# Expert numbers made with a PSUM operand, and key turns ahead of the value scans in the even quarters

### What is the reference?

```python
# x, ctx: (64, 256, 1024) f32; w, u: (1024,); W: (1024, 1024); gate_w: (8, 1024); A: (8, 16, 1024); B: (8, 1024, 16)
def wkv(w, u, k, v):                 # one recurrence per channel over 256 time steps
    def step(carry, kv_t):
        p, q, o = carry; kt, vt = kv_t
        no = maximum(o, u + kt); A = exp(o - no); E = exp(u + kt - no)
        y = (A * p + E * vt) / (A * q + E)
        no2 = maximum(w + o, kt); A2 = exp(w + o - no2); E2 = exp(kt - no2)
        return (A2 * p + E2 * vt, A2 * q + E2, no2), y
    ...

def ffn(x, W, gate_w, A, B):
    out = x @ W.T
    probs = softmax(x @ gate_w.T)
    topk_w, topk_idx = top_k(probs, 2)
    topk_w = topk_w / sum(topk_w)
    wmat = einsum('tk,tke->te', topk_w, one_hot(topk_idx, 8)) * 16.0
    h = einsum('th,erh->etr', x, A)
    return out + einsum('etr,eor->to', h * wmat.T[:, :, None], B)

x = x + wkv(w, u, layernorm(x), ctx)
x = x + ffn(layernorm(x), W, gate_w, A, B)
```

### Which lines change?

The conversion of the two expert numbers from unsigned integers to float was a `tensor_copy` from SBUF to SBUF. Now it is a `scalar_tensor_tensor` that multiplies by 1.0 and adds column 0 of `expert_ps`, a PSUM tile whose column 0 holds zero. And in quarters 0 and 2 the keys of the next quarter are now turned right behind `den`, ahead of the index search and the two scans of `ekv`, where before they were turned behind the second weight. Quarters 1 and 3 keep their order.

```diff
                     def expert_numbers():
                         if route:
                             wait(dve, S["index_ready"], ffn.count(2, j + 1))
-                            nc.vector.tensor_copy(rt[:, 0:2], top_i[:, 0:2]).then_inc(S["number_ready"], 1)
+                            nc.vector.scalar_tensor_tensor(rt[:, 0:2], top_i[:, 0:2], 1.0, expert_ps[:, 0:1].to_broadcast([P, 2]),
+                                                           ALU.mult, ALU.add).then_inc(S["number_ready"], 1)
...
                     n = s.count(PAIRS, q + 1)
-                    early = s.real and not ffn.real
+                    early = s.real and (not ffn.real or o == 0)
                     coming = (s, q + 1) if q < PAIRS - 1 else (s.ago(-1), 0)
```

### What does the profiler show before the change?

One profiled execution on the slowest core, in us unless ns is written; L12 is line 12 of the kernel. 1 busy time (PEld: TensorE's weight loads), 2 busy tenths in 40 slices (PEclk: granted clock), 3 DMA queues, 4 the chain that ended last, 5 costly groups with the idle time before them and its releaser, 6 DMA issues.

```text
span 2018.5 us, 40447 instructions
## 1 busy us (share of the span) xinstructions
PE 1896.5 (94%) x11738; PEld 1068.9 (53%) x11738; DVE 1897.9 (94%) x4280; ACT 1634.0 (81%) x3417; POOL 1426.0 (71%) x1353
## 2 busy tenths in 40 slices
PE   3199999999999999999999999999999999999999
PEld 2155555555555555555555555555555555555554
DVE  7899999999999989999999999999999999999982
ACT  5688888888888878888878888878888878888862
POOL 1677777777777767777767777767777767777760
PEclk9599999999999999999999999999999999999999
DMA  7456566556566656656656666656655655655621
GB/s 209 109 129 176 158 145 174 163 139 172 163 142 169 167 136 169 164 146 166 170 135 168 169 152 156 177 136 162 174 154 148 175 150 149 174 162 141 171 82 53
DMA packets 326201, 310.42 MB, mean 154 GB/s; under 512 B 159913, under 2 KB 292009, under 8 KB 325937
## 3 DMA queue, kind: packets, MB, share of 16 engines
q1 hardware_dynamic: 325936, 307.39, 58.7%
HBM read 139.50 MB, written 67.11 MB: 102 GB/s over the span
## 4 chain that ended last, share of the span: by engine, by line
DVE 63%; issue 18%; PE 11%; POOL 3%; ACT 1%; SPq 1%; DMA 1%; DVEq 0%; POOLq 0%
DVE q_ps L753 12%; DVE den L763 8%; DVE p_ps L753 7%; DVE past_sb L753 5%; DVE xb L778 5%; DVE xb L770 4%; DVE v_t L729 4%; DVE num L763 4%; DVE e_t L729 4%; POOL ek L367 3%; DVE x_parts L784 3%; PE out_ps L616 3%; PE out_ps L617 3%; PE out_ps L618 3%; DVE rt L809 2%
## 5 line engine op out<-in xcount | busy, mean ns | idle before, releaser
L616 PE MATMUL out_ps<-w_hi,x_parts 128*128 128x512 f16 x2048 | 778.6, 380 | 0.0
L617 PE MATMUL out_ps<-w_lo,x_parts 128*128 128x512 f16 x2048 | 778.2, 380 | 0.0
L618 PE MATMUL out_ps<-w_hi,x_parts 128*128 128x512 f16 x2048 | 778.1, 380 | 0.0
L367 POOL TENSOR_TENSOR ek<-e_t,grow 128x512 f32<-128x512 f32 x256 | 327.1, 1278 | 452.3 <-DVE e_t L729 452.3
L753 DVE TENSOR_TENSOR_SCAN q_ps<-own_ps,ek 128x255 f32<-128x255 f32 x512 | 325.2, 681 | 35.8 <-POOL ek L367 34.0
L375 POOL TENSOR_TENSOR ekv<-ek,v_t 128x512 f32<-128x512 f32 x256 | 326.4, 1275 | 30.6 <-DVE v_t L729 5.8
L395 POOL TENSOR_TENSOR y_t<-num,den 128x510 f32<-128x510 f32 x256 | 325.0, 1269 | 19.2 <-ACT den L495 9.4
L618 PEld LDWEIGHTS out_ps<-w_hi,x_parts 128*128 128x128 f16 x2048 | 200.8, 98 | 243.1 <-issue 2.7
L616 PEld LDWEIGHTS out_ps<-w_hi,x_parts 128*128 128x128 f16 x2048 | 204.3, 100 | 173.0 <-issue 1.9
L617 PEld LDWEIGHTS out_ps<-w_lo,x_parts 128*128 128x128 f16 x2048 | 200.9, 98 | 173.7 <-issue 1.9
L763 DVE SCALAR_TENSOR_TENSOR den<-ek,rho,q_ps 128x255 f32<-128x255 f32 x512 | 223.0, 477 | 5.0
(11 more groups left out here) (124 smaller groups left out, 3669.3 us busy)
## 6 DMA issues: line engine op xcount, KB each, us to landing
xb<-in_x_dram SPq DMA_DIRECT2D x128, 512.0 KB, 5.2
ctx_sb<-in_ctx_dram SPq DMA_DIRECT2D x256, 256.0 KB, 4.9
e_quad<-e_nat SPq DMA_DIRECT2D x1024, 64.0 KB, 2.0
out_dram<-xb SPq DMA_DIRECT2D x128, 512.0 KB, 3.3
xb<-in_L_ffn_W_dram SPq DMA_DIRECT2D x1, 2048.0 KB, 9.3
x_parts<-x_half SPq DMA_TRANSPOSE x128, 3.1
xn<-in_L_ffn_W_dram SPq DMA_DIRECT2D x1, 1024.0 KB, 11.4
x_parts<-in_L_ffn_W_dram SPq DMA_DIRECT2D x1, 1024.0 KB, 13.4
```

The source lines that it names most:

```text
L367: nc.gpsimd.tensor_tensor(ek[:, i], e_t[:, i], grow[:, 2 * q:2 * q + 2, :], ALU.mult).then_inc(S["ek_ready"], 1)
L616: nc.tensor.matmul(out_ps[o][:, :], x_hi[:, j, k, :], w_hi[:, k, at], start=(k == 0), stop=False)
L617: nc.tensor.matmul(out_ps[o][:, :], x_hi[:, j, k, :], w_lo[:, k, at], start=False, stop=False)
L618: nc.tensor.matmul(out_ps[o][:, :], x_lo[:, j, k, :], w_hi[:, k, at], start=False, stop=False)
```

### How long did it take before?

| what | value |
|---|---|
| median of three runs | 2020.77 us |
| the profiled execution | 2020.35 us, span 2018.5 us |
| TensorE busy, matmuls | 1896.5 us (94%) |
| VectorE busy | 1897.9 us (94%) |
| ScalarE busy | 1634.0 us (81%) |
| GpSimd busy | 1426.0 us (71%) |
| TensorE busy in the 500 us from 500 to 1000 | 489.36 us |
| VectorE busy in the same stretch | 485.14 us |

### What did the forecast say?

With VectorE earlier, TensorE's own work was taken as the bound, so only about 26 of its 29.5 us wait for `hw` would go: 2020.8 - 26 = about 1995 us, range 1988 to 2006.

### Did it help?

New time over old: 0.9822, so faster.

| | before | after |
|---|---|---|
| median of four runs, us | 2020.66 | 1985.15 (1981.15 to 1987.44) |
| ratio to before, 95% interval | 1 | 0.9822 (0.9803 to 0.9840) |
| the profiled execution: span, us | 2018.5 | 1979.3 |
| TensorE busy, us | 1896.5 | 1886.5 |
| VectorE busy, us | 1897.9 | 1820.6 |

The median before now holds a fourth run, of 2019.77 us. The kernel became 35.5 us faster by the medians. The two profiled executions differ by 39.2 us; the profiled execution after is the fastest of its four runs.

The account below looks back on a forecast made before the run.

Parts of the forecast that it names:

- the cast waits for GpSimd and a PSUM operand frees it: VectorE chain ending in `hw`: the SBUF-to-SBUF cast stands until GpSimd's instruction ends; a tiny PSUM-operand operation took 0.18 us.
- some 90 us of VectorE go: Casts of quarters 0 and 2: 1.14 + 0.28 = 1.42 us of VectorE saved per batch, over 64 batches.
- TensorE's own work becomes the bound: Once VectorE is earlier, TensorE's own work limits the kernel; most of VectorE's saving isn't on the path.
- TensorE wins about 26 us, its idle time of 29.5 us ahead of `hw` less a rest: TensorE's wait for `hw`, 29.5 us in 55 times, mean 0.54 us: about 26 us of it should go.
- waits up to 2.3 us of the first and last batches stay: TensorE's wait for `hw`: a few waits at the run's start and end, up to 2.3 us, should remain.
- VectorE's freed time turns into waits for TensorE and for `ek`: The rest of VectorE's saved time becomes its waits for TensorE and for `ek`, 34.0 us before.
- the earlier key turn keeps the waits short without reaching the end: Key turn ahead adds no work, lets GpSimd start `ek` sooner, moves index search back one turn; no gain in time.
- The slower end that was named, 2035 us: Conversion still stalls behind GpSimd; earlier key turn delays `past_sb` and GpSimd's quotient, so TensorE waits: about 2035 us, slower 0.05.

### Why the direction was right and the time below the range

The main cause: a cast of two numbers per partition, with input and output in SBUF, stood on VectorE until GpSimd's running instruction was over, 0.835 us in the mean of 128, and TensorE waited for what VectorE made behind it. With the conversion as an operation that has one operand in PSUM it took 0.127 us, beside running GpSimd instructions, and that wait went. That part alone gives the whole gain: with the conversion alone the kernel took 1981.07 us against 2018.58 before on the same chip, with both parts, measured separately, 1985.15 us against 2020.66. With the key turns alone it took 2046.63 us, and with both parts but the zero column of the new operation in SBUF 2046.29 us, both against 2018.58.

- **That the cast waits for GpSimd and a PSUM operand frees it** was read from ends that agreed within 0.02 us. The runs showed it: the operation with a PSUM operand takes 0.127 us, with the same column in SBUF 0.875 us. The Trainium skill, "SBUF — State Buffer", section "Who interferes with whom", says that VectorE and GpSimd share a pair of SBUF ports by an exclusive lock, that casts may need it, that an instruction with two SBUF inputs contends with a GpSimd one that reads SBUF, and that one with at most one SBUF input outside the two-port modes doesn't. The traces agree with each: the cast took 0.835 us in the mean, the operation with two SBUF inputs 0.875 and the one with a single SBUF input 0.127.
- **That some 90 us of VectorE go** was right: the conversions went from 106.9 to 16.3 us.
- **That TensorE's own work becomes the bound** was right: the chain that ended last went from 63% VectorE to 88% TensorE, and leaving out the conversion altogether gave no more (1984.32 us).
- **That TensorE wins about 26 us, its idle time of 29.5 us ahead of `hw` less a rest** is the step that failed: the wait was mis-sized. The rows count an engine as idle only after the recorded end of its last instruction. A 512-column matmul is recorded with 0.38 us, but the next one starts 0.216 us behind it when nothing holds it up, so each wait hides 0.16 us that is counted as busy. Added up from start to start over the trace, the matmul that turns `hw` came 38.9 us late in 59 of 128 cases before (0.66 us each, where 29.5 / 55 = 0.54 had been taken), and 1.2 us late after; its successor was late by 3.3 us before and 0.4 after. So 40.6 us of delay went. New small delays of 5.6 us came in at the first matmul of an output behind the projection, late in 48 of 128 cases after and in 3 before; with the conversion alone they are 2.0 us. That is 35 us, against 35.5 measured by the medians. The Trainium skill, "Perfetto Trace Analysis", section "Tensor Engine Instruction (MATMUL, LD_WEIGHTS)", says that the profiler estimates a matmul's end from the instruction's size. By that rule the row's 0.38 us is a model; the trace agrees, as the next matmul starts after 0.216 us.
- **That waits up to 2.3 us of the first and last batches stay** was wrong and small: 0.3 us stayed.
- **That VectorE's freed time turns into waits for TensorE and for `ek`**, GpSimd's product that VectorE's scans read, was half right. Its idle time rose from 120.6 to 158.7 us (span less busy), and the wait for `ek` took 35.4 of these 38.1 (34.0 to 69.4). The listed wait of an output's evacuation for TensorE stayed at 11 us.
- **That the earlier key turn keeps the waits short without reaching the end** holds beside the freed conversion: the `ek` wait is 69.4 us with it and 77.5 without, and the two times can't be told apart (ratios 0.9822 and 0.9810, with overlapping intervals). With the stalling cast it costs 28 us, since the cast then meets the multiplication for `ek` and stands 1.09 us instead of 0.46. The slower end that was named, 2035 us, supposed that the stall stays and that TensorE waits for a quotient delayed by up to half a microsecond in a batch; that would be up to 32 us in 64 batches, where 2035 holds 14. With the stall kept by the zero column in SBUF the kernel took 2046.29 us, and TensorE waited no more for a quotient than in the kernel before (27.3 us in 2 cases in both traces). It was the first matmul of the projection that came 34 us later in sum, behind a longer VectorE quarter.

In the two traces the starts of matmuls account for the difference of 39.2 us but for 0.4: 40.6 less at `hw` and its successor, 5.6 more at the first matmul of an output, 1.4 less at the first matmul of the projection behind the loop's turns, and 2.4 less between 512-column matmuls, where fewer ran at half the clock (the last section). Not settled is whether the change had a part in the last two; the executions that the medians come from were not traced.

### What carries over to other kernels?

Compare the end of a surprisingly long small VectorE instruction with the end of the GpSimd instruction beside it; where they agree, the price is the rest of GpSimd's instruction and not its own, and an operand in PSUM that is there anyway can free it. Size a wait of TensorE from matmul start to matmul start, since idle rows leave out what is hidden under the recorded ends. A reordering that fills a stall should be looked at anew once the stall is gone, as it may be worth nothing, and on its own may cost.

### What did the runs show of the hardware?

Most of the length of the stalled conversion isn't its own: a cast that took 0.17 us near the end of the run, where GpSimd stood idle, took up to 1.33 us before. Where the keys were turned earlier, it started 0.6 us later in its quarter, and went from 0.46 to 1.09 us in one quarter and from 1.32 to 0.73 in the other (in the mean of 64 each, from 0.44 to 1.06 and from 1.23 to 0.71).

TensorE's granted clock fell to half, 1.2 GHz, for stretches of 3.41 us behind some of the loop's turns. The one at 1032.7 us before began 1.2 us after the first matmul of the projection (L600), ahead of which TensorE had idled for 3.00 us. Idling doesn't settle it: in the same trace L600 came 3.0 us late at 429.9 us, and after 3.2 us late at 1307.5, with no such stretch behind it. These are stretches of the two traces (us, busy time of each engine, then the granted clock as a share of 2.4 GHz, DMA share and GB/s), the kernel before first:

```profile
738.00:743.00 5.00, 4.21 (x14) 2.23 (x15) 4.46 (x10) 4.81 (x12) 4.62 (x5) 0.66 0.92 209
1030.00:1037.00 7.00, 5.50 (x36) 3.13 (x37) 3.55 (x10) 3.97 (x9) 5.31 (x5) 0.76 0.50 175
1330.00:1340.00 10.00, 8.10 (x48) 4.30 (x49) 6.24 (x16) 6.83 (x13) 6.46 (x7) 0.83 0.66 174
```

and the changed kernel:

```profile
1010.00:1020.00 10.00, 8.25 (x48) 4.67 (x49) 6.83 (x18) 7.25 (x15) 7.75 (x8) 0.83 0.71 185
```

The four rows reach further than the 3.41 us at half the clock, so their clock is a mean of both levels. An estimate of what each costs is 1.7 us of full-speed work (half of 3.41; from the rows, 10 x 0.17, 7 x 0.24, 5 x 0.34). The trace before has three in its loop and the trace after one, so at most some 3.4 us of the 39.2 between the two profiled executions come from there; between 512-column matmuls it is 2.4 us by their starts. Whether the change had a part in it was not tried; the kernel with the conversion alone had one such stretch in its loop, the one without any conversion none, and the one with the key turns alone five, 23.9 us in all. What those five cost that kernel was not separated from the rest of its 28 us.
